# Reordered convolution transfers, two gather buffers, and a reworked sampling stage in a two-layer convolution and expert kernel

## What was changed

In the sampling stage the masks and offsets of all four quarters are finished on VectorE before quarter 0's taps; quarter 0's tents move to ScalarE; the tap order becomes column by column, five per PSUM bank, with all 25 taps in PSUM; GpSimd's taps need two operations less, its two whole-mask operations go, and it clears only a part of the tap tile; the middle tent in y is made by ScalarE; the maximum of all offsets and its flag move into the product loop. The bias of the projected input is added in four groups, the halo waits for four of six clearings, and the shift copies are split: +1 and +2 on SyncE, -2 and -1 on GpSimd. In the expert layers the gather gets a second buffer. The convolution weights are loaded after the first two expert copies, the last unit's planes are read half, and the load of expert 3 follows the last stack.

```diff
@@ sync
-            sp.wait_ge(s_xpb, 1)
-            sp.wait_ge(s_zero, 6)
+            sp.wait_ge(s_xpb, NG)
+            sp.wait_ge(s_zero, 4)
...
-            for d in (-2, -1, 1, 2):
...
+            shifted_copies(sp, (1, 2), s_shift[0])
@@ expert_weights
-                if m == 0:
-
-                    sp.wait_ge(M[0]["routed"], 1)
-                    sp.dma_start(shared[:, 0:WC_N], wc).then_inc(s_wc, 16)
-                    sp.dma_start(shared[:, WC_N:WC_N + C], row_c.partition_broadcast(P)).then_inc(s_wc, 16)
...
                 for b in range(2):
                     copy_w1(b, b)
+                if m == 0:
+                    sp.wait_ge(M[0]["w1cur1"], 16)
+                    sp.dma_start(shared[:, 0:WC_N], wc).then_inc(s_wc, 16)
+                    sp.dma_start(shared[:, WC_N:WC_N + C], row_c.partition_broadcast(P)).then_inc(s_wc, 16)
@@ the stacked planes
-                    sp.dma_start(stack[i % 2][sh::SHIFTS].rearrange("p g y x -> p g (y x)"),
-                                 cpad_d[i][:, :].rearrange("(g c) n -> c g n", g=NCC)[:, :, at:at + RUN]).then_inc(s_stack[i % 2], 16)
-                if i == 3:
-                    for j in range(2):
-                        sp.wait_ge(s_planes[j], 16 * len(PE_UNITS) // 2)
-                    sp.dma_start(arena[:, 3 * EW:4 * EW], experts[1][3]).then_inc(s_w, 16)
+                    run = RUN // 2 if u == SPLIT_U else RUN
+                    sp.dma_start(stack[i % 2][sh::SHIFTS].rearrange("p g y x -> p g (y x)")[:, :, 0:run],
+                                 cpad_d[i][:, :].rearrange("(g c) n -> c g n", g=NCC)[:, :, at:at + run]).then_inc(s_stack[i % 2], 16)
+            sp.wait_ge(s_stack[(len(PE_UNITS) - 1) % 2], 16 * SHIFTS * (len(PE_UNITS) // 2))
+            sp.dma_start(arena[:, 3 * EW:4 * EW], experts[1][3]).then_inc(s_w, 16)
@@ gpsimd
-                    pool.wait_ge(s_xpe, NT)
-                    nc.gpsimd.tensor_tensor(xi[HALO][:, HALO:HALO + NT, :], xi[HALO][:, HALO:HALO + NT, :],
-                                            rowpart("in_b").unsqueeze(1).broadcast_to([P, NT, C]), ALU.add).then_inc(s_xpb, 1)
+                    for g in range(NG):
+                        pool.wait_ge(s_xpe, (g + 1) * GT)
+                        rows = xi[HALO][:, HALO + g * GT:HALO + (g + 1) * GT, :]
+                        nc.gpsimd.tensor_tensor(rows, rows, rowpart("in_b").unsqueeze(1).broadcast_to([P, GT, C]), ALU.add).then_inc(s_xpb, 1)
...
-            pool.wait_ge(s_mask, 1)
-            G_.tensor_tensor(mk, mk, per_point(smax1), ALU.subtract).then_inc(s_exl, 1)
-            pool.wait_ge(s_mask, 2)
-            link(G_.tensor_tensor(mk, mk, per_point(ssum1), ALU.mult))
+            pool.wait_ge(s_zero, 6)
+            pool.wait_ge(s_halo, 16 * 2 * NIMG)
+            shifted_copies(pool, (-2, -1), s_shift[1])
+
+            pool.wait_ge(s_t0, 1)
             for qt in range(1, QUARTERS):
...
                 if qt >= 2:
-                    pool.wait_ge(s_prod, ADDENDS * (qt - 2) + 1)
-                    pool.wait_ge(s_tcp, TAP_GROUPS * (qt - 1))
-                    link(G_.memset(taps.rearrange("p y x c -> p (y x c)"), 0.0))
+                    pool.wait_ge(s_tcp, WIN * (qt - 1))
+                    G_.memset(taps[:, 0:3, 3:], 0.0)
+                    link(G_.memset(taps[:, 3:].rearrange("p y x c -> p (y x c)"), 0.0))
...
-                    if jy == 1:
-                        link(G_.tensor_tensor(ty, ty, tentY1[1], ALU.add))
-                        link(G_.tensor_tensor(ty, mk_, ty, ALU.subtract))
+                    pool.wait_ge(s_tent, made + y_ready)
+                    link(G_.tensor_tensor(ty, ty, mk_, ALU.mult))
...
-                link(gather(0))
-                gather_rows()
-                for b in (1, 2):
-                    pool.wait_ge(s["xT_ps"], b)
-                    link(gather(b))
-                    gather_rows()
+                link(gather(0, 0))
+                gather_rows(0)
+                pool.wait_ge(s["routed"], 2)
+                link(gather(1, 1))
+                gather_rows(1)
+                pool.wait_ge(s["xT_ps"], 1)
+                link(gather(2, 0))
+                gather_rows(0)
@@ scalar
+            exps(0)
+            ox_, oy_ = (omr[:, i * KP:(i + 1) * KP, 0:QTG] for i in range(2))
+            for to, src in ((tentX0, ox_), (tentY0, oy_)):
+                nc.scalar.activation(to[0], src, ACT.Relu, scale=-1.0)
+                nc.scalar.activation(to[2], src, ACT.Relu)
+                nc.scalar.activation(to[1], src, ACT.Abs).then_inc(s_row, 1)
...
+            def taps_to_psum(qt, groups):
+
+                for g in groups:
+                    n = qt * WIN + g
                     if n >= RING:
-                        old = n - RING
-                        act.wait_ge(s_prod, old // TAP_GROUPS * ADDENDS + 1 + PER_BANK * (old % TAP_GROUPS + 1))
-                    nc.scalar.activation(tap_bank(n), flat[:, g * PER_BANK:(g + 1) * PER_BANK], ACT.Copy).then_inc(s_tcp, 1)
+                        act.wait_ge(s_prod, WIN * (n - RING + 1))
+                    nc.scalar.activation(tap_bank(n), tapsA[qt % 2][:, :, DX_ORDER[g]], ACT.Copy).then_inc(s_tcp, 1)
...
             for qt in range(1, QUARTERS):
                 act.wait_ge(s_taps, qt)
                 if qt + 1 < QUARTERS:
                     tents(qt + 1)
-                taps_to_psum(qt)
+                taps_to_psum(qt, range(RING))
                 dcn_out(qt - 1)
+                if qt + 1 < QUARTERS:
+                    middle_tent(qt + 1)
+                taps_to_psum(qt, range(RING, WIN))
@@ vector
-            offsets_out(range(0, QT))
-            centre(first)
-            offsets_out(range(QT, 2 * QT))
-            dve.wait_ge(s_exp, 1)
-            divide(first)
+            for qt in range(QUARTERS):
+                offsets_out(range(qt * QT, (qt + 1) * QT))
+                if qt:
+                    dve.wait_ge(s_exp, qt)
+                    divide(slice((qt - 1) * QTG, qt * QTG))
+                centre(slice(qt * QTG, (qt + 1) * QTG))
+            dve.wait_ge(s_exp, QUARTERS)
+            divide(slice((QUARTERS - 1) * QTG, TG))
...
+                V.tensor_tensor(tentY0[jy], tentY0[jy], mk_, ALU.mult).then_inc(s_dve, 1)
...
-            offsets_out(range(2 * QT, NT))
-            V.tensor_reduce(smax1, mk[:, :, rest].rearrange("p s c -> p c s"), AX.X, ALU.max).then_inc(s_mask, 1)
-
-            V.tensor_reduce(tiny[:, 1:2], omr[:, 0:2 * KP].rearrange("p s c -> p (s c)"), AX.X, ALU.max,
-                            apply_absolute_value=True).then_inc(s_mx, 1)
...
-            dve.wait_ge(s_shift, 16 * 24)
...
             for n in range(QUARTERS * ADDENDS):
                 qt, i = n // ADDENDS, n % ADDENDS
...
+                dx, dy = DX_ORDER[i // WIN], i % WIN
+                group = n // WIN
+                if n == WIN:
+                    dve.wait_ge(s_shift[0], 16 * 12)
+                elif n == 3 * WIN:
+                    dve.wait_ge(s_shift[1], 16 * 12)
+                if n == ADDENDS:
+                    V.tensor_reduce(tiny[:, 1:2], omr[:, 0:2 * KP].rearrange("p s c -> p (s c)"), AX.X, ALU.max,
+                                    apply_absolute_value=True).then_inc(s_mx, 1)
...
-                                factor.unsqueeze(2).broadcast_to([P, QTG, CG]), ALU.mult).then_inc(s_prod, 1)
+                                tap_bank(group)[:, dy].unsqueeze(2).broadcast_to([P, QTG, CG]), ALU.mult).then_inc(s_prod, 1)
@@ tensor
-                    pe.wait_ge(s["xd"], b * 16 + 32)
-                    block_in()
+                    pe.wait_ge(s[f"xd{1 - buf}"], (b + buf) * 8 + 16 if buf else b * 8 + 16)
+                    block_in(1 - buf)
```

More of the change, by code:

```diff
@@ L37 @@
 ADDENDS = WIN * WIN
-PER_BANK, TAP_GROUPS, RING = 8, 3, 4
-TAP_ORDER = (WIN * WIN - 1,) + tuple(range(WIN * WIN - 1))
+RING = 4
+DX_ORDER = (2, 3, 4, 0, 1)
+TENTS = 8
 GPAD = H - 1
@@ L183, in build @@
         tentX0, tentX1 = ([points(v[:, j * TN:(j + 1) * TN]) for j in range(3)] for v in (tok, th[:, KC * HW:]))
[L184 to L188, removed]
+        tentY0 = [points(tok[:, (3 + j) * TN:(4 + j) * TN]) for j in range(3)]
+        tentY1 = [points(shared[:, j * TN:(j + 1) * TN]) for j in range(2)]
+        tprod0, tprod1 = points(tok[:, 6 * TN:7 * TN]), points(shared[:, WA_N:WA_N + TN])
+        smax, ssum = (blocks[:, 2 * TAPN + i * QTG:2 * TAPN + (i + 1) * QTG] for i in range(2))
         def tap_bank(n):
-            return PS[:, n % RING, :].rearrange("p (s c) -> p s c", s=PER_BANK)
-        xd = blocks[:, 0:C]
+            return PS[:, n % RING, 0:WIN * QTG].rearrange("p (y c) -> p y c", y=WIN)
+        xd = [blocks[:, 0:C], blocks[:, NT * P + 6 * P:NT * P + 8 * P]]
         xT = blocks[:, C:2 * C].rearrange("p (k n) -> p k n", k=KC)
@@ L263, in build @@
             norms.append({k: sem(f"{k}_{n}") for k in ("mean", "centred", "squared", "var", "std", "recip", "spread", "normed")})
```

(120 more changed lines are left out.)

85 lines of the change are left out of this document (27 added, 58 removed).

## What the kernel has to compute

```
x = x + deformable_conv(channel_norm(x))     # x: 2 images, 256 channels, 32 x 32
t = tokens(x); t = t + experts0(norm(t))     # 2048 tokens x 256, 8 experts, top 2, hidden 1024, ReLU
x = image(t);  x = x + gated_conv(channel_norm(x))   # 1x1 to 512, depthwise 7x7 on 448 channels, gates, 1x1
t = tokens(x); t = t + layernorm_experts1(norm(t))   # 8 experts, top 2, biases, GELU

deformable_conv(x):
    xproj  = x @ in_w + in_b
    x1     = gelu(norm(depthwise3x3(x) + dw_b))
    offset = x1 @ off_w + off_b              # 16 groups x 9 points x (x, y)
    mask   = softmax over the 9 points of x1 @ mask_w + mask_b
    out    = sum over points of mask * bilinear(xproj, point + offset)
    return out @ out_w + out_b
```

## The kernel as it stood

| what | value |
|---|---|
| median of three runs | 1178.92 us |
| profiled execution's own time | 1178.88 us |
| its span | 1177.1 us |
| TensorE matmul busy | 975.1 us (83%) |
| VectorE, ScalarE, GpSimd busy | 469.9, 308.1, 336.2 us |
| chain that ended last: TensorE, VectorE, GpSimd, DMA | 69%, 9%, 8%, 8% |
| one offset tile taken out of PSUM (VectorE, L887) | 0.61 us |
| one tap step on VectorE (L928 or L931) | 0.76 us, 0.79 from start to start |
| one mul and add pair on GpSimd (L475, L478) | 2.78 us from start to start |
| maximum of all offsets (VectorE, L941) | 4.94 us |
| one quarter's taps on GpSimd, with its waits | 34.6 us (186.7 to 221.3) |
| last tap product ends | 284.6 us |
| shifted copies | issued from 82.0, DMA engines busy to about 128 us |
| one block of an expert layer | 7.25 us |

### Profiler output for the unedited kernel

One profiled execution on the slowest core, in us unless ns is written; L12 is line 12 of the kernel. 1 busy time (PEld: TensorE's weight loads), 2 busy tenths in 40 slices (PEclk: granted clock), 3 DMA queues, 4 the chain that ended last, 5 costly groups with the idle time before them and its releaser, 6 DMA issues.

```text
span 1177.1 us, 18539 instructions
## 1 busy us (share of the span) xinstructions
PE 975.1 (83%) x6290; PEld 806.3 (69%) x6291; DVE 469.9 (40%) x770; ACT 308.1 (26%) x763; POOL 336.2 (29%) x418
## 2 busy tenths in 40 slices
PE   7988566789439999999995498977189999999992
PEld 5665466677339999999994232225179999999982
DVE  2926997897830000000002599976800000000004
ACT  2333012200401111111111441002434444444431
POOL 4050188860012333333333120000023333333320
PEclk8979578899759999999997599988589999999995
DMA  3029700001975444445453079966854445444526
GB/s 138 0 42 168 140 2 1 1 1 67 420 304 192 178 178 178 178 178 183 178 179 145 12 238 212 236 136 275 352 195 178 178 178 178 182 179 178 183 94 218
DMA packets 38413, 189.97 MB, mean 161 GB/s; under 512 B 6656, under 2 KB 9088, under 8 KB 25344
## 3 DMA queue, kind: packets, MB, share of 16 engines
q1 hardware_dynamic: 27528, 156.02, 39.6%
q0 software_dynamic: 7920, 25.70, 6.7%
q10 hardware_dynamic: 2928, 7.76, 2.2%
HBM read 73.57 MB, written 20.95 MB: 80 GB/s over the span
## 4 chain that ended last, share of the span: by engine, by line
PE 69%; DVE 9%; POOL 8%; DMA 8%; issue 3%; ACT 2%; SPq 1%; DVEq 0%; ACTq 0%; POOLq 0%
PE PS L1467 23%; PE PS L1478 23%; PE PS L1559 6%; DMA arena<-in_ex 4%; POOL shared L475 3%; POOL blocks L478 3%; PE PS L1528 3%; PE PS L1416 2%; DVE tokens L1201 2%; PE PS L1327 2%; PE PS L1320 2%; PE PS L1458 2%; PE PS L1350 1%; DMA blocks<-th_d,cur_g 1%; PE PS L1363 1%
## 5 line engine op out<-in xcount | busy, mean ns | idle before, releaser
L1467 PEld LDWEIGHTS PS<-blocks,tokens 128*128 128x128 f32 x2496 | 295.3, 194 | 9.4 <-issue 4.2
L1467 PE MATMUL PS<-blocks,tokens 128*128 128x128 f32 x2496 | 296.3, 278 | 4.3 <-ACT blocks L715 1.9
L1478 PE MATMUL PS<-arena,blocks 128*128 x1248 | 282.6, 379 | 1.8 <-DVE blocks L1186 0.9
L1478 PEld LDWEIGHTS PS<-arena,blocks 128*128 128x128 f32 x1248 | 231.0, 190 | 30.8 <-issue 2.6
L1416 PE MATMUL PS<-ctab,tokens 128*128 128x128 f32 x800 | 109.2, 292 | 30.1 <-ACT tokens L643 18.2
L1184 DVE COPY blocks<-PS 128x256 f32<-128x256 f32 x39 | 16.6, 425 | 281.4 <-PE PS L1478 281.4
L1186 DVE TENSOR_TENSOR blocks<-PS,tokens 128x256 f32<-128x256 f32 x39 | 16.6, 425 | 279.6 <-PE PS L1478 279.6
L1416 PEld LDWEIGHTS PS<-ctab,tokens 128*128 128x128 f32 x800 | 95.2, 150 | 44.3 <-DVE tokens L969 33.9
L969 DVE TENSOR_TENSOR tokens<-arena,PS 128x1024 f32<-128x1024 f32 x96 | 109.6, 1216 | 9.0 <-ACT PS L637 5.9
L503 POOL DMA_INDIRECT y_d<-blocks,cur_s x78 | 78.1, 1001 | 60.7 <-POOL cur_s L519 59.1
L499 POOL DMA_INDIRECT blocks<-th_d,cur_g x78 | 77.0, 987 | 60.4 <-POOL cur_g L495 57.8
(11 more groups left out here) (250 smaller groups left out, 1033.5 us busy)
## 6 DMA issues: line engine op xcount, KB each, us to landing
tokens<-arena SPq DMA_DIRECT2D x78, 1024.0 KB, 4.7
arena<-in_ex SPq DMA_DIRECT2D x16, 2048.0 KB, 21.9
arena<-cpad_d SPq DMA_DIRECT2D x48, 304.0 KB, 10.9
arena<-y_d SPq DMA_DIRECT2D x16, 512.0 KB, 7.5
arena<-arena SPq DMA_DIRECT2D x8, 600.0 KB, 12.1
cpad_d<-arena ACTq DMA_DIRECT2D x6, 722.0 KB, 8.1
th_d<-tokens POOLq DMA_DIRECT2D x2, 2048.0 KB, 14.8
arena<-arena SPq DMA_DIRECT2D x8, 320.0 KB, 10.1
```

What stands on the lines that cost most here:

```text
L1467: ins = T.matmul(PS[:, 1 + 2 * buf + j // 4, (j % 4) * P:(j % 4 + 1) * P], w1cur[buf][:, k * HID + j * P:k * HID + (j + 1) * P], xT[:, k], ...
L1478: ins = T.matmul(PS[:, 5, 0:C], hT[buf][:, j], arena[:, bass.ds(e * EW + (KC * HID + j * C), C)], start=(j == 0), stop=(j == KH - 1))
```

## On the chip

The edit saved 1.7% of the run time.

The kernel after takes 1160.7 us, the median of four runs (1158.73 to 1165.64), the kernel before 1180.27 us beside it. The ratio is 0.9831, 95% interval 0.9804 to 0.9858: about 20 us, or 1.7%, less. The profiled execution of the kernel after took 1158.73 us, its span is 1156.7 us, 20.4 less than before.

The account below looks back on a forecast made before the run. VectorE's 100 tap products, the first expert layer's loads and the 7x7 convolution's stacked planes were taken to bound the kernel. Sampling -7, first expert layer -3 and convolution -5 took 1178.9 to 1164 us, range 1156 to 1172.

Parts of the forecast that it names:

- The change as a whole: Whole kernel: 1178.9 to 1164 us; chance 0.86 of over 0.5% faster, 0.10 within 0.5%, 0.04 slower.
- Products begin 6 us later, at 157.3: Sampling stage: all quarters' offsets and masks come first, so the first tap product starts near 157.3, 6 us later.
- The loop shrinks from 133.3 to 120: VectorE's tap products: four quarters of 28.3 us, the 4.9 reduction and 2 more make 120 instead of 133.3.
- GpSimd builds a quarter in 28 to 30 us instead of 34.6: Sampling loop: GpSimd builds each quarter's taps in some 28 to 30 us instead of 34.6.
- The 4.9 us reduction fills the wait for quarter 1: Sampling loop: the 4.9 us reduction fills the first of VectorE's waits at a new quarter.
- The first product took 4.73 because its factor lay in SBUF: Sampling loop, kernel before: the first tap product takes 4.73 us because its factor lies in SBUF.
- First expert layer -2, and 0.9 for the third gather: First expert layer: convolution weights no longer share DMA with the first expert copy, -2 us; third gather, 0.9; -3 in the sum.
- Steady expert blocks gain nothing from two gather buffers: Expert layers: steady blocks, 7.25 us each, never wait for a gather, so two buffers bring nothing there.
- 7x7 convolution -5: 7x7 convolution: expert load no longer before unit 5's planes, where TensorE waits 6.76 and takes 14.2 instead of 12.5; -5 us.
- The shift copies: Shift copies before the products: taken as 46 us; half of them now issued by GpSimd.
- the forecast's other side: Shift copies take twice 46 us, landing after the fifth product (+10); GpSimd paces quarters as now, planes still late: 1190 us.

## Looking back

### Why the prediction was right, and where its sizes were off

Main cause. The kernel is 20.4 us shorter in the profiled execution, 10.1 in the sampling stage and 10.3 behind it. In the sampling stage the products and their waits shrank by 14.8 us (136.7 to 121.9 from the first product to the expert loads) and began 4.7 later. The main cause there is GpSimd, which builds the taps of the next quarter and now delivers every 29.5 us instead of 34.6: with two operations per quarter added to it again the loop grew by 6.4 us. The other 8.4 were not tried apart; by the timelines they are the rest of GpSimd's and ScalarE's waits in front of the quarters. Behind the sampling stage the changed order of the transfers gave 4.6 us in the 7x7 convolution, where with all the old orders back the stage took 99.6 us instead of 95.2, and 2.3 at the start of the first expert layer; the second gather buffer gave 1.2 there and 0.5 in the second layer; the remaining 1.7 lie in stretches that vary by more than that between executions. Not all of the 2.3 repeats: in two further kernels with the new order block 0 started 55.6 and 55.7 us after the loads, against 54.3 here and 56.5 before.

Two one-sided kernels show that each half pays without the other: the transfers alone gave a ratio of 0.9888 to the kernel before, the sampling stage with the second gather buffer alone 0.9885, 13 and 14 us with an interval of 4 either way. The whole gave 0.9831, 20 us. That the halves simply add up is allowed by these intervals and not shown by them, as the middles add to 27.

- The change as a whole. Forecast -15 us, measured -19.6 by the medians and -20.4 in the profiled execution. The time lies in the range, and the forecast is too small mainly in the sampling stage, by 3 us.
- Products begin 6 us later, at 157.3. Right in mechanism: all offsets and masks now come before quarter 0's taps. The forecast had 24.3 us from the last offset tile out of PSUM to the first product; it took 24.0. The product came at 156.1 because TensorE had that tile ready at 131.4 us, 0.9 sooner than before, which is luck: in five further executions with the new order the first product came between 156.7 and 159.6. With the old order it came at 151.3 and 154.2. By the means of both groups the start is 5 us later.
- The loop shrinks from 133.3 to 120. Measured 118.4 (156.06 to 274.5). This is the mis-sized term, with the start: the forecast was -7 for the two, the measurement -10.1. The forecast allowed 2 us for losses at the quarters' starts that did not come: the products after quarter 1's start ran nearly without a wait, 10 in 11.4 us and 65 in 73.6. It also read the kernel before wrongly: not each new quarter waited 3.5 us for GpSimd and 2.9 for ScalarE. The waits for GpSimd were 3.53, 1.40 and 1.53, and those for ScalarE 2.93 at quarters 1 and 2 only. As the sum took the measured 133.3 for the whole, its result does not hang on this.
- GpSimd builds a quarter in 28 to 30 us instead of 34.6. Measured 29.5 (183.8 to 213.3). That this pays was tested by giving GpSimd two further 1.41 us operations per quarter: the loop grew by 6.4 us, to 128.2. At quarter 2 the taps are in PSUM 0.4 us before they are needed; VectorE and GpSimd are now in balance.
- The 4.9 us reduction fills the wait for quarter 1. Right: cut to 0.7 us it moved quarter 1 by 1.3 us and the end of the loop by 0.4.
- The first product took 4.73 because its factor lay in SBUF. Right: with all 25 factors of quarter 0 read from SBUF the quarter took 50.7 us instead of 28.4. Little of the 3.6 us saved there was on the path, though: before, quarter 0 ended in a wait of 3.53 us for GpSimd. The Trainium skill, "SBUF — State Buffer", section "Who interferes with whom", says that a VectorE instruction with two SBUF inputs contends with a GpSimd instruction that reads SBUF; by that rule, the trace agrees, also in that a product with one factor in PSUM is not slowed (1.13 us from start to start beside a busy GpSimd). The same section says that a reduction on this chip never contends; here it takes 4.94 us in both kernels, each time with GpSimd at work beside it, and GpSimd's operations keep their length (1.41 us after), which agrees; no run has the same reduction without GpSimd beside it.
- First expert layer -2, and 0.9 for the third gather. Measured -2.3 and -1.2. The -1.2 repeats: 8.54 us from block 1's to block 2's first matmul before, 7.34 to 7.38 in the kernels with two buffers. The -2.3 does not: block 0 started 54.1 to 55.7 us after the expert loads in six executions with the new order, 56.5 before, and 58.1 with all the old orders put back. The two that came at 55.6 and 55.7 waited for the gather of block 0, a path that the forecast left out.
- Steady expert blocks gain nothing from two gather buffers. Right: 7.25 us a block before and after.
- 7x7 convolution -5. Measured -4.6 (3.7 to 4.6 over five executions), with a part of the mechanism missed: unit 5's wait fell from 6.76 to 2.57 us, but its matmuls still took 14.1 us, where the forecast set 12.5 beside them: in their first 6.3 us the granted clock was 0.73 (0.72 before), then 1.00. Unit 3's wait grew by 1.6 while unit 2's shrank by 1.3. That the size fits so well is in part luck. Expert 3's load put back alone brought the wait to 11.3 us and the stage to 101.7. The half read of the last unit showed no effect on the path, as TensorE went into that unit without a wait before too; it was not tried by itself.
- The shift copies. The forecast took them for 46 us, from 82 to 128; that was misread, as 128 is where SyncE's issuing ended. By the windows' DMA shares the engines were busy with them until about 141 before, 59 us, and in the kernel after from 74.6 until about 148, 73 us. Split over two issuers they were slower, though not twice as slow as the forecast's other side feared, and they still landed ahead of the first product at 156.1 and cost nothing. That the split is what slowed them was not tried.

The windows of the kernel before (first) and after (second) that show the end of the shift copies: stretch, its length, busy us of PE, PEld, DVE, ACT and POOL, granted clock, DMA share, GB/s.

```profile
134.00:140.00 6.00, 0.00 (x0) 0.00 (x0) 5.97 (x9) 0.00 (x0) 0.00 (x0) 0.50 0.91 195
140.00:146.00 6.00, 0.14 (x1) 0.09 (x2) 5.81 (x2) 1.11 (x1) 3.83 (x1) 0.50 0.14 31
```

```profile
140.00:146.00 6.00, 0.00 (x0) 0.00 (x0) 5.79 (x9) 0.95 (x2) 0.00 (x0) 0.50 0.98 139
146.00:148.00 2.00, 0.00 (x0) 0.00 (x0) 1.93 (x3) 0.00 (x0) 0.00 (x0) 0.50 0.87 113
148.00:150.00 2.00, 0.00 (x0) 0.00 (x0) 1.90 (x4) 0.00 (x0) 0.00 (x0) 0.50 0.13 20
```

### What to carry to other kernels

A helper engine that builds the next piece while the main engine works is worth speeding up only until its pace meets the main engine's; here two operations of 1.4 us beside 20 others were worth 6.4 us, and 0.4 us of slack is left. A slow operation in front of a wait is worth little by itself: the 4.7 us product stood ahead of a wait of 3.5. Work that has to be done anyway (here a 4.9 us reduction) costs little if it is placed where the trace shows a wait. A transfer that nobody needs soon should be issued behind those that the critical engine waits for: a single 2 MB load ahead of 2.4 MB of planes made TensorE start on these planes 4 to 6 us later.

### What the runs showed of the hardware

- Two engines with the same kind of access took turns instruction by instruction: with both inputs in SBUF VectorE's products went from 1.13 to 2.03 us each and GpSimd's operations from 1.41 and 1.21 to 2.27 and 2.08, so both lost. With one input in PSUM neither was slowed.
- Ten MB of copies within SBUF took 59 us from one issuer and 73 us when half were issued by GpSimd; single ones issued there landed 20 to 55 us after their issue (medians by size), against 10 to 12 us before; those that SyncE still issued took 16 to 39. Which of the two, the second issuer or the overlap of both halves, is responsible was not tried.
- The loop repeated within 0.2 us over executions, while TensorE's stages before and behind it moved by 2 to 3 us with nothing changed in them, at granted clocks (mean of the execution) between 0.893 and 0.903. The same 32 matmuls at the end of the offsets took 3.6 to 3.9 us in four executions and 6.8 in four; the granted clock over them was 0.90 in the kernel after and 0.50, the lower level of 1.2 GHz, in the kernel before, and TensorE had worked without a gap in the 5 us ahead of them in both.
